# Hybrid kernel of attention, mixing and two tree networks: the mixing chain stretched over nine units, two outputs in every unit

### Which function is being tuned?

```python
def reference(x, Q, K, VO, W_write, W_read, decay, log_alpha, W_in, b_in, W_out):   # x: 8 x 256 x 128
    x = x + attention(layernorm(x), Q, K, VO)           # softmax(xQ'(xK')'/sqrt(128)) @ (x VO)
    x = x + ffn(layernorm(x), W_in, b_in, W_out)
    x = x + mixing(layernorm(x), W_write, W_read, decay, log_alpha)
    x = x + ffn(layernorm(x), W_in, b_in, W_out)
    return x

def ffn(x, W_in, b_in, W_out):                          # 8 trees of 255 nodes, depth 7
    logits = x @ W_in.T + b_in
    decisions = (logits > 0)                            # left or right at each node
    acts = silu(logits)
    dmap = one_hot(nodes on the path that the decisions take from the root to a leaf)
    return (acts * dmap) @ W_out.T

def mixing(out, W_write, W_read, decay, log_alpha):     # chunks of 64 tokens, state W
    gamma = sigmoid(decay); v = out @ W_write.T; wk = out shifted by one token; rk = out
    # per chunk: reads = (W @ rk) * gamma**p + ((rk @ wk.T) * M) @ v;  W = gamma**64 * W + v.T @ wk (decayed)
    return exp(log_alpha) * (reads @ W_read.T)
```

### Which lines change?

All rounds are written out instead of a loop over rounds 2 to 4, and every link of the mixing chain gets a new place: network output and statistics in unit 1, normalisation in unit 2, transpose and rd in unit 3, scores and mask in the next round's unit 0, values and zd in its unit 1, output and xn in its unit 2, second normalisation in its unit 3, the way back in units 0 and 1 of the round after that. On VectorE the links come after the leaves of their unit. Output step 7 moves from the next round's unit 0 to its unit 1, between the logits 1 and 2, so that every unit has two outputs; ScalarE's copy of the accumulator follows it there. The bank that holds the values and the one that holds the mixed output are swapped. At the end of the attention the order of the last pieces changes: TensorE runs output 1 and gather 2 ahead of the first transposes back, and the last group's transposes are split in two; VectorE's and ScalarE's pieces of the attention in round 0 are moved as well, and most mask steps of GpSimd go into rounds 0 and 1. In order below: GpSimd, ScalarE, VectorE, TensorE.

```diff
             a_norm(GROUPS)
-            for n in range(MASK_FIRST, BITS):
+            pool.wait_ge(ln1b_ready, TILES)
+            for n in range(MASK_FIRST):
                 mask_step(n)
-            pool.wait_ge(mask_steps, BITS)
-            nc.gpsimd.tensor_copy(mask[:, T:MW], mask[:, 0:MW - T]).then_inc(mask_ready, 1)
             a_norm(GROUPS + 1)
             a_shift_of(1)
+            mask_step(MASK_FIRST)
...
+            def unit(i, q):
+                n = UNITS * i + q
+                if q == 2 and mixes(i):
                     rsqrt(0, i)
-                if post == "attention" and q in (1, 2):
-                    a_norm(GROUPS + 1 + q)
-                    a_shift_of(1 + q)
-                if post == "mix" and q == 3:
-                    pool.wait_ge(r_ready, i)
+                if q == 3 and mixes(i - 1):
+                    rsqrt(1, i - 1)
+                if n in (1, 3):
+                    a_norm(GROUPS + 2 + n // 2)
+                    a_shift_of(2 + n // 2)
+                if q == 0 and mixes(i - 1):
+                    pool.wait_ge(r_ready, i - 1)
                     nc.gpsimd.tensor_tensor(xr[:], xm[:], r[:], ALU.add).then_inc(xr_ready, 1)
-                if post == "mixed":
-                    rsqrt(1, i - 1)
+                if q == 1 and mixes(i - 2):
+                    pool.wait_ge(xn_ready, i - 2)
+                    nc.gpsimd.tensor_copy(xs[:, (i - 3) * TILES:(i - 2) * TILES, :], xn[:]).then_inc(xs_ready, 1)
                 low(i, 2 * q)
-                if post == "mixed":
-                    nc.gpsimd.tensor_copy(xs[:, bass.ds((i - 2) * TILES, TILES), :], xn[:]).then_inc(xs_ready, 1)
-                if not (isinstance(i, int) and i == ROUNDS - 1 and q == UNITS - 1):
+                if n < STEPS * ROUNDS // 2 - 1:
                     low(i, 2 * q + 1)
...
+                step = {0: 4, 2: 5, 4: 6, 5: 7}.get(n)
+                if step:
+                    mask_step(step)
+                if step == BITS - 1:
+                    pool.wait_ge(mask_steps, BITS)
+                    nc.gpsimd.tensor_copy(mask[:, T:MW], mask[:, 0:MW - T]).then_inc(mask_ready, 1)
...
+                    a_exp(g, 0)
+                    if g == GROUPS - 1:
+                        a_high(0)
+                    a_exp(g, 1)
...
+            def unit(i, q):
                 n = UNITS * i + q
-                if fd and q == 2:
-                    net_high(i - 1)
-                if post == "mix" and q == 3:
-                    act.wait_ge(rd_done, i)
-                    nc.scalar.copy(rd[:, :, 1:], b1[:].rearrange("p (b t) -> p b t", b=BPG)).then_inc(rd_ready, 1)
+                if q == 1 and i:
+                    take_ffn(i)
                 silu_inner(i, q)
                 high(i, 2 * q, inner_acts, 2 * n + 2)
-                if post == "attention" and q == 0:
-                    a_normalise(1)
-                    a_gathered(GROUPS - 1)
-                if isinstance(i, int) and i == ROUNDS - 1 and q == UNITS - 1:
+                if n == STEPS * ROUNDS // 2 - 1:
                     last_leaf(n, 2 * q + 1)
                     return
                 silu_leaf(i, q)
-                if post == "attention" and q:
-                    a_high(q)
                 high(i, 2 * q + 1, leaf_acts, n + 1)
-                if post == "mix" and q == 3:
-                    act.wait_ge(zd_done, i)
-                    nc.scalar.copy(zd[:], b1[:]).then_inc(zd_ready, 1)
-                if post == "attention" and q in (1, 2):
-                    a_normalise(1 + q)
-                if post == "mix" and q == 1:
+                if n == 0:
+                    a_gathered(GROUPS - 1)
+                if q == 0 and mixes(i - 2):
+                    net_high(i - 2)
+                if q == 1 and mixes(i - 1):
+                    act.wait_ge(zd_done, i - 1)
+                    nc.scalar.copy(zd[:], b2[:]).then_inc(zd_ready, 1)
+                if q == 2 and mixes(i):
                     normalise(0, r, xm, r_ready, i)
-                if take:
-                    take_ffn(i)
-                if post == "mixed":
+                if q == 3 and mixes(i):
+                    act.wait_ge(rd_done, i)
+                    nc.scalar.copy(rd[:, :, 1:], b1[:].rearrange("p (b t) -> p b t", b=BPG)).then_inc(rd_ready, 1)
+                if q == 3 and mixes(i - 1):
                     normalise(1, ln2, xn, ln2_ready, i - 1)
...
+                if n in (0, 2, 4):
+                    a_normalise(1 + n // 2)
+                if n in (1, 3, 5):
+                    a_high(1 + n // 2)
+            for i in range(ROUNDS):
+                for q in range(UNITS):
+                    unit(i, q)
...
             def a_slot(slot):
-                g = slot - 6
-                if 0 <= g < GROUPS:
-                    a_low(g)
-                g = slot - 5
-                if 0 <= g < GROUPS:
-                    a_residual(g)
-                    a_stats_of_residual(g)
                 if slot == 5:
-                    a_normalise(GROUPS, 0, ln1b_ready)
+                    a_residual(0)
+                    a_stats_of_residual(0)
...
+                if slot == 5:
+                    a_normalise(GROUPS, 0, ln1b_ready)
+                if slot == 6:
+                    a_residual(1)
+                    a_low(0)
+                    a_stats_of_residual(1)
...
+            def unit(i, q):
+                n = UNITS * i + q
                 decide(i, q)
...
+                right_side(i, q)
+                left_side(i, q)
+                leaves(i, q)
+                if q == 0 and mixes(i - 1):
                     dve.wait_ge(mask_ready, 1)
                     for b, bank in enumerate((b2, b0)):
-                        dve.wait_ge(s_done, BPG * i - BPG + b + 1)
+                        dve.wait_ge(s_done, BPG * (i - 2) + b + 1)
                         nc.vector.tensor_tensor(pt[:, b, :], bank[:, 0:MW], mask[:], ALU.mult).then_inc(pt_ready, 1)
-                if post == "mixed":
+                if q == 1 and mixes(i - 2):
+                    net_low(i - 2)
+                if q == 1 and mixes(i):
+                    wait(dve, xr_ready, i - 1)
+                    ffn_out(i, xm[:], xs[:, (i - 1) * TILES:i * TILES, :], xm_ready)
+                    statistics(0, xm, xm_ready, i)
+                if q == 1 and i > GROUPS:
+                    old = xs[:, (i - GROUPS - 1) * TILES:(i - GROUPS) * TILES, :]
+                    dve.wait_ge(xs_ready, i - GROUPS)
+                    ffn_out(i, old, old, final_ready)
+                if q == 2 and mixes(i - 1):
                     dve.wait_ge(mix_done, i - 1)
                     dve.wait_ge(xr_ready, i - 1)
-                    nc.vector.tensor_tensor(xn[:], b2[:].rearrange("p (n d) -> p n d", d=D), xr[:],
+                    wait(dve, xs_ready, i - 2)
+                    nc.vector.tensor_tensor(xn[:], b1[:].rearrange("p (n d) -> p n d", d=D), xr[:],
                                             ALU.add).then_inc(xn_ready, 1)
                     statistics(1, xn, xn_ready, i - 1)
-                if post == "mix" and q == 1:
...
-                    a_stats_of_residual(1 + q)
-                if post == "attention" and q == 3:
-                    a_low(2)
-                if post == "attended":
-                    a_low(3)
-                right_side(i, q)
-                if post == "mix" and q == 1:
-                    mean_and_variance(0)
-                if post == "mixed":
-                    mean_and_variance(1)
-                left_side(i, q)
-                leaves(i, q)
-                if post == "attention" and q == 1:
-                    a_low(1)
-                if post == "attention" and q in (0, 1):
-                    a_residual(2 + q)
...
+                if n in (0, 2):
+                    a_residual(2 + n // 2)
+                if n in (1, 3):
+                    a_stats_of_residual(2 + n // 2)
+                if n in (2, 4, 6):
+                    a_low(n // 2)
...
-                for back, part in ((6, a_back), (5, a_output), (4, a_gather)):
+                for back, part in ((5, a_output), (4, a_gather)):
...
-            for slot in range(A_STEPS):
+            for slot in range(A_STEPS - 1):
                 if slot == 4:
                     pe.wait_ge(wc_ready, 1)
                 a_slot(slot)
+            a_output(1)
+            a_gather(2)
+            a_back(0)
+            a_turn(GROUPS - 1, 0)
...
+            def mix_turn(i):
+                pe.wait_ge(r_ready, i)
+                pe.wait_ge(ffn_in_ready, 3)
+                wait(pe, xn_ready, i - 1)
+                transposes(b1, r, rd_done)
...
+            def unit(i, q):
+                n = UNITS * i + q
                 logits(i, q, 0)
                 logits(i, q, 1)
-                if post == "attention" and q == 0:
-                    a_output(2)
-                if post == "mixed":
-                    mix_out(i - 1)
+                if q == 1 and i:
```

(166 more changed lines are left out.)

46 lines of the change are left out of this document (8 added, 38 removed).

### What did one profiled run look like?

How to read it: one execution, slowest core, us unless ns; L and a number is a source line. 1 busy time by engine, 2 the same in 40 slices (tenths; PEclk the granted TensorE clock), 3 DMA queues, 4 the chain that set the end, 5 groups by cost and what they waited for, 6 DMA issues and landing times.

```text
span 283.5 us, 3728 instructions
## 1 busy us (share of the span) xinstructions
PE 253.6 (89%) x1160; PEld 194.9 (69%) x1176; DVE 176.0 (62%) x381; ACT 191.7 (68%) x291; POOL 197.6 (70%) x158
## 2 busy tenths in 40 slices
PE   6889599699988998959987799877999999999995
PEld 2568487477766886648766587656777777778773
DVE  3988768676483666455674545755556647664753
ACT  2298267978668646766667567675487975875971
POOL 2489723898758768676675867756787785986681
PEclk9999989999999999999999999999999999999999
DMA  7800000000000000000000000000001001000101
GB/s 219 366 0 3 0 1 0 2 0 0 0 1 2 0 0 0 2 1 0 0 0 0 0 0 0 0 0 0 0 2 38 0 2 37 0 0 0 39 0 37
DMA packets 5198, 5.35 MB, mean 19 GB/s; under 512 B 385, under 2 KB 4673, under 8 KB 4929
## 3 DMA queue, kind: packets, MB, share of 16 engines
q1 hardware_dynamic: 4672, 4.78, 5.0%
q10 hardware_dynamic: 512, 0.40, 0.5%
HBM read 4.14 MB, written 1.05 MB: 18 GB/s over the span
## 4 chain that ended last, share of the span: by engine, by line
PE 61%; ACT 16%; DVE 13%; issue 5%; DMA 2%; POOL 1%; another core or an unknown queue 1%; DVEq 0%; ACTq 0%; SPq 0%; POOLq 0%
PE ps L919 25%; PE ps L883 7%; PE ps L882 7%; PE ps L881 7%; ACT ah L483 4%; ACT act_buf L476 4%; PE ps L915 3%; ACT act_buf L469 3%; ACT r L459 2%; DVE side L671 2%; PE ps L796 2%; DVE side L678 2%; DMA xs<-in_x 2%; PE ps L956 2%; PE ps L819 2%
## 5 line engine op out<-in xcount | busy, mean ns | idle before, releaser
L335 POOL TENSOR_TENSOR al<-act_buf,ah 128x1024 fp32r<-128x1024 f32 x63 | 149.8, 2398 | 49.2 <-ACT ah L483 49.2
L469 ACT ACTIVATE act_buf<-ps,col_sb 128x512 f32<-128x512 f32 x64 | 43.3, 686 | 65.8 <-DVE side L678 32.4
L483 ACT CAST ah<-act_buf 128x1024 fp32r<-128x1024 f32 x63 | 66.2, 1051 | 2.6
L881 PE MATMUL ps<-xh,win_lo 128*128 128x512 f32 (+1 forms) x128 | 58.7, 459 | 7.0 <-ACT act_buf L469 7.0
L919 PE MATMUL ps<-ah,wout_lo 128*128 128x512 f32 x128 | 51.2, 400 | 0.0
L883 PE MATMUL ps<-xh,win_hi 128*128 128x512 f32 (+1 forms) x128 | 50.6, 395 | 0.0
L882 PE MATMUL ps<-xl,win_hi 128*128 128x512 f32 (+1 forms) x128 | 50.6, 395 | 0.0
L919 PE MATMUL ps<-ah,wout_hi 128*128 128x512 f32 x128 | 50.6, 395 | 0.0
L663 DVE TENSOR_SCALAR dec<-ps,col_sb 128x512 bf16<-128x512 f32 x32 | 23.9, 748 | 39.1 <-PE ps L883 39.1
L688 DVE SCALAR_TENSOR_TENSOR act_buf<-ps,col_sb,side 128x512 f32<-128x512 f32 x64 | 45.1, 747 | 3.1 <-DVE side L678 2.4
L919 PE MATMUL ps<-al,wout_hi 128*128 128x512 f32 x128 | 40.4, 396 | 0.0
(11 more groups left out here) (109 smaller groups left out, 302.4 us busy)
## 6 DMA issues: line engine op xcount, KB each, us to landing
xs<-in_x SPq DMA_DIRECT2D x4, 256.0 KB, 5.1
act_buf<-in_w_in SPq DMA_DIRECT2D x1, 1024.0 KB, 8.0
act_buf<-in_w_out SPq DMA_DIRECT2D x1, 1024.0 KB, 9.9
out_tokens<-xs SPq DMA_DIRECT2D x3, 256.0 KB, 2.3
bits<-in_bits_c SPq DMA_DIRECT2D x1, 576.0 KB, 10.8
sq_sb<-in_squares ACTq DMA_DIRECT2D x1, 256.0 KB, 5.2
out_tokens<-xs SPq DMA_DIRECT2D x2, 128.0 KB, 1.9
qk_sb<-in_q_k ACTq DMA_DIRECT2D x1, 64.0 KB, 3.5
```

Of the source, the lines that this page charges most:

```text
L335: nc.gpsimd.tensor_tensor(al[:, a, :, :], act_buf[:, a, :, :], ah[:, a, :, :].bitcast(F32), ALU.subtract).then_inc(low_ready, 1)
L469: nc.scalar.activation(act_buf[:, t % ABUF, j, :], ps[j][:], ACT.Silu, bias=bias[:, 4 * q + j:4 * q + j + 1]).then_inc(inner_acts, 1)
L483: nc.scalar.copy(ah[:, a, :, :], act_buf[:, a, :, :]).then_inc(high_ready, 1)
L881: nc.tensor.matmul(bank, lo, rhi, start=start, stop=False)
```

### How long did it take before?

| | before |
|---|---|
| device time, median of 3 | 285.18 us (285.17 to 285.24) |
| profiled execution | 285.46 us, span 283.5 us |
| TensorE busy (PE) | 253.6 us, 89% of the span |
| VectorE, ScalarE, GpSimd busy | 176.0, 191.7, 197.6 us |
| share of PE in the chain that ended last | 61% (ScalarE 16%, VectorE 13%, issue 5%) |
| granted TensorE clock | 0.994 |

### Did it help?

Faster: a run takes 8.1% less time than it did.

| | before | after |
|---|---|---|
| device time, median | 285.21 us (4 runs, 285.17 to 286.69) | 262.45 us (4 runs, 261.97 to 262.64) |
| ratio | | 0.9188, 95% interval [0.9156, 0.922] |
| span of the profiled execution | 283.5 us | 260.5 us |
| PE, DVE, ACT, POOL busy | 253.6, 176.0, 191.7, 197.6 us | 252.7, 174.6, 193.7, 193.2 us |

The account below looks back on a forecast made before the run. TensorE was taken to set the time in the mixing rounds, with removable waits on other engines. 285.2 - 14.5 (waits) - 2 (round 0) - 1 (start) + 4 (reserve) = 271.7; predicted 271.5 us, range 268 to 276.5.

Parts of the forecast that it names:

- The waits in the mixing rounds vanish: TensorE's waits before the mixing scores (7.5 us) and before the logits (7.0 us) nearly vanish: 14.5 us saved.
- Two outputs in every unit as part of the reason: Every unit gets two outputs where the second had one, helping remove TensorE's waits; no size of its own.
- Statistics ahead of the sides as the reason of the silu's lateness: Statistics move behind the leaves, helping remove TensorE's 7.0 us wait before the logits for the previous unit's silu.
- The reserve of 4 us for new short waits: 4 us added for decisions held up by statistics and for GpSimd's mask steps between the low parts.
- The start: Attention's end: output and gather work partly fills TensorE's 4.7 us wait for normalised tiles; first logits then wait; 1 us saved.
- The decision in round 0: TensorE's 2.9 us wait in round 0, from residual statistics ahead of the sides, mostly comes back: 2 us saved.
- The way to the slower side: VectorE and GpSimd in strict order delay each of 32 units half a microsecond, and the start: 287 us; slower 0.04.

### Why was the prediction wrong?

The main cause of the 22.8 us is where the links of the mixing chain stand. With the whole chain put back in its old places, in an otherwise changed kernel with three outputs in a round's first unit and one in its second, the kernel took 279.13 us; with the chain in its new places 262.56 us. Of these 16.6 us 15.0 are left between executions at full clock (277.5 against 262.5 us), and rounds 1 to 5 of the profiled ones differ by 15.6 us (158.0 against 142.4 us). The prediction named this cause, and its direction was right; the size was not: 271.5 us with a range of 268 to 276.5 was forecast, 262.45 us was measured. Term by term:

- **The waits in the mixing rounds vanish, worth 14.5 us.** Right as a mechanism, 1.6 us too small: rounds 1 to 5 gave 16.1 us. The waits themselves depended in part on the loop over rounds 2 to 4, which the prediction did not weigh: with only the loop written out they were 12.8 us instead of 14.5, and a round at full clock took 33.31 instead of 33.97 us. A listed wait counts from the modelled end of a matmul. A 512-column matmul is listed with 0.395 us, but the next one starts 0.233 us behind it, so a wait is 0.16 us longer than listed; the waits before the scores and the logits were 11, and 11 x 0.16 = 1.8 us.
- **Two outputs in every unit as part of the reason.** Wrong. Alone they made the kernel before slower (295.89 us), undone they left the changed one at 262.56 us. The slack did not come from them.
- **Statistics ahead of the sides as the reason of the silu's lateness.** Only in part. Put back in the changed kernel, they cost 6.3 us in rounds 1 to 5, mostly as waits for ScalarE's r and zd. But with them and the next network's input moved behind in the kernel before, and its loop written out, it took 285.12 us, ratio 0.998 [0.9929, 1.0032]: a round at full clock fell from 33.31 us (loop written out alone) to 31.92 us, and lower clock in three rounds and a new wait of 1.5 us in round 5 took that back. In the changed kernel with the first half of the chain back in its old places rounds 1 to 5 took 148.1 us, with both halves 158.0. In the old order links follow each other within one unit, many of them ahead of the unit's own work, and with one wait removed another stayed: the one before the scores, 2.0 us, came for the next network's input where it had come for rd. What the second half costs without the first was not measured.
- **The reserve of 4 us for new short waits**, for decisions held up by statistics and for GpSimd with its mask steps. This is the step that failed, with the start below. All that came in the rounds is a wait of 0.3 us for a decision, one of 0.4 us for r, and 0.6 us more in round 6, where no wait is listed and the last group's transposes back now stand. VectorE, ScalarE and GpSimd are busy for 67 to 74% of the span, and in the windows of the mixing rounds for 18 to 25 of 27 to 31 us: with a unit between two links, no longer wait was left.
- **The start, worth 1 us.** It gave 4.7 us. The prediction put 4.7 us of waits for normalised tiles at the attention's end. Only 2.98 us of them stand there; the first of the three rows below is an early wait. It measured 0.7 us after the change, but that gained nothing: both kernels come to the same matmuls at 28.66 and 28.53 us, the changed one with a granted clock of 0.50 from 10 to 12 us on its way. Before (start, us, line, operation, idle before):

```profile
7.58 1.01 PE L796 MATMUL ps<-sq_sb,lnt 128*128 128x128 f32 x4 [1.76 <-DVE lnt L574]
...
33.05 0.33 PE L796 MATMUL ps<-sq_sb,lnt 128*128 128x128 f32 x1 [2.50 <-DVE lnt L574]
33.86 0.92 PE L796 MATMUL ps<-sq_sb,lnt 128*128 128x128 f32 x3 [0.48 <-DVE lnt L574]
```

The prediction saw this wait and the new one before the first logits, which measured 1.06 us. It missed what followed the wait before: the granted clock fell to the lower level, 1.2 GHz, just after TensorE had started again. The windows of the kernel before (length, PE, PEld, DVE, ACT, POOL, granted clock):

```profile
32.00:34.00 2.00, 0.47 (x2) 0.28 (x2) 1.60 (x4) 0.00 (x0) 1.91 (x4) 1.00 0.00 0
34.00:36.00 2.00, 1.99 (x10) 1.69 (x11) 1.93 (x8) 1.18 (x4) 1.34 (x3) 0.67 0.00 0
36.00:38.00 2.00, 2.00 (x8) 1.64 (x7) 1.97 (x8) 1.98 (x7) 0.00 (x0) 0.50 0.00 0
```

Output and gather took 1.86 and 2.79 us there, and 1.05 and 1.89 us after the change: 1.7 us. The waits shrank from 2.98 to 1.06 us, and half of the last group's transposes, 0.4 us, moved into round 0. The other 0.7 us lie in the transposes that waited: they came one by one as VectorE had the tiles, 1.57 us from the first of them to the output behind them against 0.43 us after the change, and only 0.48 us of that is listed as a wait. With mask steps and order of the start put back, the kernel took 265.67 us, and the first logits came 3.5 us later: most of the start is these two parts. They were undone together, so their shares are open.

- **The decision in round 0, worth 2 us.** The wait shrank from 2.9 to 0.3 us at most, and round 0 gave 2.8 us. Which of the moved pieces of round 0 gave it was not tested.

The sum of the misses: 3.4 us of reserve, 3.7 at the start, 0.8 in round 0 and 1.6 in the rounds make 9.5 us; forecast and measured times are 9.1 us apart, as the forecast sum was rounded down by 0.2 us and the profiled executions differ by 0.2 us more than the medians. The way to the slower side, half a microsecond lost in every unit, did not come about: in the last two rounds, eight units, only those 0.6 us were added.

### What carries over to other kernels?

When a chain of small steps over all engines is threaded through a loop that one engine bounds, give each link a place a whole unit behind what it needs, and behind the unit's own work. Links of several iterations may well share a unit, as long as none waits for another there: in the changed kernel unit 1 holds links of three groups' mixings. Moving one or two links here gained nothing in the kernel's time (ratios 1.0055 and 0.998; 1.4 us a round at full clock for the two), moving all gained 15 us. Look at the granted clock before calling a move useless. Here the listed waits went in full, with what the modelled ends hide, and a reserve for waits that no row showed was not needed. Price an idle stretch on TensorE with the clock that it costs afterwards as well.

### What did the runs show of the hardware?

A wait can cost the clock, and not in every execution. In a run of the kernel before with only its loop written out, the same stretch, unit 3 of rounds 2, 3 and 4, each with a wait before the scores, took 13.89, 12.20 and 13.87 us (windows, as above):

```profile
119.43:133.32 13.89, 10.71 (x45) 8.12 (x43) 7.35 (x12) 8.22 (x10) 7.54 (x5) 0.88 0.00 1
154.43:166.63 12.20, 9.05 (x44) 6.97 (x43) 7.33 (x12) 7.67 (x10) 7.00 (x5) 1.00 0.00 1
187.73:201.60 13.87, 10.73 (x45) 8.12 (x43) 7.33 (x12) 8.20 (x10) 7.51 (x5) 0.88 0.00 0
```

The slow ones have a mean granted clock of 0.88, and cost 1.7 us each. Round 0 shows the same: 27.6 us at full clock in the kernel before, 29.2 us in three kernels with the same order there, where a wait of 2.7 us for the same decision had low clock behind it (0.94 for the round). Over 13 executions of the kernel before the time goes with the mean granted clock: 284.9 to 285.4 us at 0.994, 285.9 to 287.8 us at 0.982, 287.4 us at 0.976, and up to 290.7 us at 0.965. The changed kernel, whose clock stays at full speed from the first logits to the last in the trace, took 261.97 to 262.64 us. The Trainium skill, TensorE: Matmul & The Clock Gate, section What's actually happening, says that the gate knows only a half and a full rate; the traces agree, with 0.50 in the window from 36 us above, 1.00 in most others, and the 0.67 and 0.88 as means of both.

GpSimd and VectorE held each other up at the start of the kernel before. A mask factor that takes 0.55 us took 2.66 us beside a subtraction of 2.27 us, and the four normalised tiles took 2.00 us beside mask steps, 1.12 us without them after the change; with the mask steps put back there it was 1.93 us again:

```profile
26.32 2.66 POOL L289 TENSOR_SCALAR factor<-bits,one,gpow 128x256 f32<-128x256 bf16 x1
26.36 2.27 DVE L645 TENSOR_TENSOR wout_lo<-act_buf,wout_hi 128x2048 fp32r<-128x2048 f32 x1
...
32.37 0.55 POOL L289 TENSOR_SCALAR factor<-bits,one,gpow 128x256 f32<-128x256 bf16 x1
32.40 2.00 DVE L574 TENSOR_SCALAR lnt<-xs,mv,rstd 128x128 f32<-128x128 f32 x4 [1.41 <-POOL rstd L282]
```

The Trainium skill, SBUF — State Buffer, section SBUF: two separate sides, says that the two engines share a port pair as an exclusive lock for a whole instruction, taken by GpSimd's operations and by VectorE's with two inputs in SBUF. The first pair of rows agrees: the subtraction has two inputs in SBUF, and 2.66 us is its 2.27 us and less than a factor more. The two rows start only 0.04 us apart, so they do not tell which had the ports first.
